# Decay differences of the late scan slots in two full-width VectorE operations, and the output-weight scaling kept on VectorE

**Trace summary.** The page is one execution under the profiler, slowest core; times in us unless marked ns, Lnnn a source line. Parts: engine busy times, 40 slices in busy tenths (PEclk is TensorE's granted clock), DMA queues, the critical chain, the costliest instruction groups (busy, mean ns, idle before and its releaser), DMA issues.

```text
span 475.8 us, 8567 instructions; the slowest of 8 cores (468.3 to 475.8 us)
## 1 busy us (share of the span) xinstructions
PE 399.7 (84%) x2892; PEld 281.2 (59%) x2892; DVE 396.1 (83%) x812; ACT 282.4 (59%) x669; POOL 300.3 (63%) x296
## 2 busy tenths in 40 slices
PE   6879788899999979899797887888989999345787
PEld 4445556576777656666575664756646666225556
DVE  3388788899998968999999999995868975992766
ACT  1468889898988865757555746763032233670512
POOL 1416458879778746867665866857694635687710
PEclk8788999999999979999998999998999999875879
DMA  7801173343423443412357412200090000100000
GB/s 195 283 3 50 24 118 60 80 99 64 97 68 85 105 118 65 111 55 83 90 142 253 123 48 84 72 0 2 26 354 20 2 0 1 29 21 1 3 1 11
DMA packets 20282, 36.26 MB, mean 76 GB/s; under 512 B 3856, under 2 KB 9744, under 8 KB 19472
## 3 DMA queue, kind: packets, MB, share of 16 engines
q1 hardware_dynamic: 20240, 35.73, 28.2%
HBM read 35.33 MB, written 0.39 MB: 75 GB/s over the span
## 4 chain that ended last, share of the span: by engine, by line
DVE 35%; PE 35%; issue 9%; ACT 9%; POOL 6%; DMA 4%; SPq 1%; DVEq 0%; POOLq 0%; ACTq 0%
PE bank L478 14%; DVE rel L1667 7%; DVE u L1676 5%; POOL OH L2310 3%; DVE yv L1702 3%; PE bank L759 3%; DVE ug L1584 3%; PE bank L549 2%; PE bank L593 2%; DMA bcp<-in_bcp 2%; PE bank L618 2%; DMA wB<-in_wob 2%; DVE gs L1656 2%; PE bank L627 2%; PE bank L583 2%
## 5 line engine op out<-in xcount | busy, mean ns | idle before, releaser
L478 PE MATMUL bank<-hTs,wA 128*128 128x512 bf16 x384 | 93.2, 380 | 15.0 <-DVE u L1676 15.0
L1676 DVE SCALAR_TENSOR_TENSOR u<-bank,chn,u 128x511 f32<-128x511 f32 (+2 forms) x96 | 71.2, 742 | 0.9
L478 PEld LDWEIGHTS bank<-hTs,wA 128*128 128x128 bf16 x384 | 36.9, 99 | 53.8 <-issue 20.9
L2184 POOL TENSOR_TENSOR yb<-yv,gs 128x512 f32<-128x512 f32 x31 | 39.5, 1273 | 26.6 <-DVE yv L1702 24.4
L2200 POOL TENSOR_TENSOR yb<-yb 128x512 bf16<-128x512 f32 x31 | 32.5, 1047 | 34.4 <-ACT ysq L1234 32.9
L549 PE MATMUL bank<-wB,yb 128*128 128x256 bf16 x384 | 50.1, 281 | 0.8 <-DVE yb L1721 0.8
L1221 ACT ACTIVATE bank<-rel 128x512 f32<-128x512 f32 x32 | 19.3, 602 | 43.3 <-DVE rel L1667 41.6
L618 PE MATMUL bank<-Mm,xbuf 128*128 128x128 f32 x256 | 36.5, 287 | 9.7 <-DVE yv L1702 7.9
L549 PEld LDWEIGHTS bank<-wB,yb 128*128 128x128 bf16 x384 | 38.0, 99 | 7.9 <-issue 1.3
L618 PEld LDWEIGHTS bank<-Mm,xbuf 128*128 128x128 f32 x256 | 32.4, 198 | 12.1 <-issue 6.1
L1193 ACT ACTIVATE xbuf<-bank,dtv 128x128 f32<-128x128 f32 x128 | 36.3, 373 | 5.2 <-PE bank L583 5.1
(11 more groups left out here) (281 smaller groups left out, 987.4 us busy)
## 6 DMA issues: line engine op xcount, KB each, us to landing
wA<-in_win SPq DMA_DIRECT2D x32, 256.0 KB, 5.9
csb<-csd SPq DMA_DIRECT2D x32, 256.0 KB, 5.2
wB<-in_wob SPq DMA_DIRECT2D x8, 512.0 KB, 7.1
w<-in_w SPq DMA_DIRECT2D x2, 1664.0 KB, 12.5
CB<-in_wbc SPq DMA_DIRECT2D x2, 1024.0 KB, 11.1
w<-in_w SPq DMA_DIRECT2D x1, 2048.0 KB, 13.4
yb<-in_wmod SPq DMA_DIRECT2D x4, 256.0 KB, 8.6
wbs<-in_wmod SPq DMA_DIRECT2D x1, 1024.0 KB, 6.7
```

Source lines behind the costliest of these rows:

```text
L478: last = nc.tensor.matmul(out, wpart(a, kt), hpart(c, kt), start=n == 0, stop=n == 5)
L1676: nc.vector.scalar_tensor_tensor(out=u[:, n % 2, d:S], in0=bank[0][:, 0:S - d], scalar=chn[:, hid, 3 - d:4 - d], in1=u[:, n % 2, d:S], op0 ...
L2184: nc.gpsimd.tensor_tensor(yb[:, n % 8, :], yv[:, n % 2, :], gs[:, n % 4, :], ALU.mult)\
```

**Timings so far.**

| | value |
|---|---|
| median of 3 runs | 479.48 us (476.13 to 480.02) |
| profiled execution, span of its slowest core | 475.8 us |
| spans of the 8 cores | 468.3 to 475.8 us |
| PE busy | 399.7 us (84%) |
| VectorE (DVE) busy | 396.1 us (83%) |
| GpSimd (POOL) busy | 300.3 us (63%) |
| ScalarE (ACT) busy | 282.4 us (59%) |
| slots 16 to 31, by the first and last start of `rel` on VectorE | 185.6 to 318.7 us |

**Task.**

```python
A = -jnp.exp(A_log)
dt = jax.nn.softplus(dt + dt_bias)
A_cum = jnp.cumsum(A * dt, axis=-1)              # per head, inside a chunk
Lmat = jnp.exp(segsum(Ac))                       # exp(cs[l] - cs[s]) for s <= l
Y_diag = jnp.einsum('bclhn,bcshn,bhcls,bcshd->bclhd', Cc, Bc, Lmat, Xc)
...
y = (Y_diag + Y_off).reshape(b, s, H, P) + D_res
h32 = y * jax.nn.silu(gate)
h32 = g * jax.lax.rsqrt(var + EPS)               # per group of heads
return norm_w * h32 @ out_proj_w.T
```

**Change tried.** From slot 16 on, `rel` is made by two VectorE operations of 512 columns with two tensors as sources: min(csb, cs) between taps 1 and 2, and then, in place, minus cs between taps 2 and 3. The value is the same: min(csb, cs) - cs = min(csb - cs, 0). `rel_done` now counts two steps for each late head, and the buffer of `csb` is free after the first of them. The scaling of the output weights is on VectorE in all slots, behind the first state step.

```diff
+        def rel_steps(n):
+            return n + 1 + max(0, n + 1 - BY_ACT)
...
-                        sp.wait_ge(q["rel_done"], n - 1)
+                        sp.wait_ge(q["rel_done"], rel_steps(n - 2))
...
-                    act.wait_ge(q["rel_done"], n + 1)
+                    act.wait_ge(q["rel_done"], rel_steps(n))
...
-                    if s >= BY_ACT:
-                        since("wo_scaled", n)
-                        act.wait_ge(d_wB[k % 2], 16 * (k // 2 + 1))
-                        nc.scalar.activation(wB[:, k % 2, m, :], wB[:, k % 2, m, :], ACT.Copy, scale=chn[:, h2[1], 6:7])\
-                            .then_inc(q["wo_scaled"], 1)
...
-                    for t in range(TB):
-                        last = nc.vector.tensor_scalar(rel[:, t * P:(t + 1) * P], csb[:, n % 2, t * P:(t + 1) * P],
-                                                       cs[:, t, hid:hid + 1], 0.0, ALU.subtract, ALU.min)
-                    last.then_inc(q["rel_done"], 1)
+                    tiles = "p (t n) -> p t n"
+                    own_sums = cs[:, :, hid:hid + 1].to_broadcast([P, TB, P])
+                    nc.vector.tensor_tensor(rel[:].rearrange(tiles, t=TB), csb[:, n % 2, :].rearrange(tiles, t=TB),
+                                            own_sums, ALU.min).then_inc(q["rel_done"], 1)
+
+                def subtracted():
+                    if s < BY_ACT or not h0:
+                        return
+                    n, hid = h0
+                    dve.wait_ge(q["rel_done"], BY_ACT + 2 * (n - BY_ACT) + 1)
+                    tiles = "p (t n) -> p t n"
+                    own_sums = cs[:, :, hid:hid + 1].to_broadcast([P, TB, P])
+                    nc.vector.tensor_tensor(rel[:].rearrange(tiles, t=TB), rel[:].rearrange(tiles, t=TB),
+                                            own_sums, ALU.subtract).then_inc(q["rel_done"], 1)
...
                 tap(2)
+                subtracted()
                 group_step(s, 2)
...
-                if h2 and s < BY_ACT:
+                if h2:
                     k, m = divmod(h2[0], HG)
```

**Predicted.** VectorE was taken to bound the late slots; 2.53 us added against 2.35 us removed, net put at +0.1 us a slot over 16 slots, hence +1 to +2 us and 480.5 us, range 473 to 486 us.

**Outcome.** The edit cost 0.85% of the run time.

The changed kernel is slower by 0.85%: 480.81 us (median of 16 runs, 478.65 to 483.49) against 477.01 us for the kernel before (median of 16). The ratio is 1.0085, with a 95% interval from 1.0063 to 1.0107. The profiled execution has a span of 479.3 us on its slowest core, core 0, against 475.8 us before.

What follows compares the result with a forecast made beforehand.

Steps and rivals of the forecast that it cites:

- VectorE bounds the late slots: Late slots: VectorE, busy 29.69 of 30 us, sets the pace, so its gain or loss goes nearly whole into the end.
- the min pays a contended price and the subtraction not: Late slot: min runs beside GpSimd's work, 1.30 us; subtraction starts when GpSimd waits for ScalarE, 0.67 us.
- the scaling costs 0.56 us: Late slots: the output-weight scaling adds 0.56 us a slot to VectorE, its mean in the early slots.
- the sum: VectorE per late slot: min, subtraction and scaling add 2.53 us against 2.35 us removed; +0.18 us, net put at +0.1 us.
- the same +1 to +2 us: Whole kernel: net +0.1 us a slot over 16 late slots, claimed to lengthen the time by +1 to +2 us.
- the Exp comes at about the same moment: ScalarE, late slots: Exp now waits for the subtraction behind tap 2, claimed to start about when it did before; no size.
- ScalarE has slack: Late slots: ScalarE, busy 18.05 of 30 us, loses the scaling but was claimed to have slack; no gain priced.
- The named way to the other side: Late slots: min unslowed by GpSimd, scaling 0.3 us; saves 0.7 us a slot, about 468 us; faster by over 1%: 0.17.

**Why the prediction was right in its range, and what it had wrong or left out.**

**The main cause.** The change made the kernel 0.85% slower (480.81 us against 477.01 us) because the two full-width VectorE operations, 0.68 us each by themselves, are held up by GpSimd until they take as long as the four they replace (2.33 us a slot for 2.35 us), and because the second of them ends later in the slot. The min starts while GpSimd multiplies `yb` and takes 1.42 us (median); the subtraction meets the end of CE and takes 0.83 us. The subtraction also stands behind one more convolution tap, so the Exp on ScalarE starts 0.57 us later. Moving the output-weight scaling off ScalarE shortens its chain of Exp, Square and Tanh by 0.40 us. What is left makes `xT`, VectorE's next step behind the Tanh, later, and the slot 0.16 us longer: 15 intervals of late slots (from 16 on) take 133.5 us and not 131.1 us. The other loss lies behind the last head, in the drain, from the last gate `gs` to the first sum into `x_sb`: there the scaling on VectorE costs 1.8 us on cores at full clock (13.7 us against 11.9 us).

Two runs show that the hold-up is what takes the gain away. With GpSimd's two products cut to 8 columns, and VectorE's stream untouched, both operations took 0.68 us and the late slots 121.1 us. With all work kept and only the min moved ahead of `yv`, the late slots took 122.9 us and the kernel 470.09 us, 1.6% faster than the kernel before.

**That VectorE bounds the late slots** was half right. It was busy for 29.69 of 30 us, but already in the kernel before `xT` started 0.10 us behind the end of the Tanh in every late slot, so ScalarE's chain was on the path too. With the scaling off VectorE and at the end of ScalarE's chain, VectorE had 0.34 us a slot less to do than in the changed kernel and the late slots took 133.3 us, no less. VectorE's work ahead of the Exp counts nearly in full; its work between Exp and `xT` counts where it outlasts the Tanh. It does with the four old operations, where the scaling alone took the late slots to 135.6 us.

**That the min pays a contended price and the subtraction not.** The min was put at 1.30 us and measured 1.42 us as a median, 1.51 us as a mean. The subtraction was put at 0.67 us and measured 0.83 us, since CE is itself delayed by the min (1.00 to 1.45 us) and so still runs when the subtraction starts. The mechanism was right for the min; for the subtraction it was wrong that GpSimd would be waiting. The two terms were short by 0.2 and 0.15 us.

**That the scaling costs 0.56 us**, its mean in the early slots, was too much: it measured 0.34 us at a point of the late slot where GpSimd is mostly waiting. And taking it off VectorE again did not make the late slots shorter.

**The agreement of the sum is in part luck.** Its three terms came to 1.507 + 0.826 + 0.337 = 2.67 us against a forecast of 2.53 us, which would be +0.3 us a slot; the slot grew by 0.16 us, against +0.1 us forecast, because the slot's end is set by the Exp and the Tanh and not by that sum. The forecast of 480.5 us also stood on 479.48 us, a median of 3 runs, where 16 runs give 477.01 us; from there the same +1 to +2 us gives 478 to 479 us. The measured step is +3.8 us by the medians, two to four times the forecast one, still within 1% and inside the range.

**That the Exp comes at about the same moment, and that ScalarE has slack,** are the steps that failed. ScalarE was busy 18.05 of 30 us, but the Exp came 0.57 us later in the slot and so that much nearer to `xT`. With only the two operations changed, and the scaling still between Exp and Square, the kernel took 485.22 us and VectorE stood idle 11.9 us before `xT`; with the scaling moved behind the Tanh it took 481.81 us and 5.9 us. So taking the scaling off ScalarE, which by itself makes the kernel 1.45% slower (484.88 us), is what keeps the two operations from costing 1.8%.

**What the sum left out** is the drain. It counted 16 slots and nothing behind them. In the last two slots no convolution fills VectorE, and the scaling stands between the products of the last heads and the last sums. With the scaling of the last two heads alone back on ScalarE the drain was 11.9 us on the cores at full clock, as in the kernel before, and 13.7 us in the changed kernel. The ratio to the kernel before was then 1.0043 and not 1.0085, though the intervals of the two overlap.

**The named way to the other side**, no hold-up by GpSimd, was priced at 0.7 us a slot and 468 us. It did not happen in the changed kernel, but the run that moved the min clear of GpSimd's product measured 0.7 us a slot and 470.09 us.

**What to carry to other kernels.**

Before an operation with two SBUF sources is placed on VectorE, look in the timeline at what GpSimd does in that very half microsecond; here the same instruction cost 0.68 or 1.42 us, and its place in the stream was worth more (10 us) than the rewrite itself. A share of busy time is not slack: ScalarE was 60% busy, and 0.5 us in the middle of its chain between two VectorE operations cost 5.9 us over 15 slots (139.2 us against 133.3 us, by its place alone). And when work is moved in a pipelined loop, price its last iterations apart, where nothing else covers it.

**What the runs showed of the hardware.**

A hold-up is a wait for what is left of the other engine's operation, and it stands inside the length of the held instruction, not as idle time in front of it. Whoever starts first is not slowed. The two rows of the changed kernel where the most was left:

```profile
218.49 1.28 POOL L2196 TENSOR_TENSOR yb<-yv,gs 128x512 f32<-128x512 f32 x1
218.67 1.64 DVE L1667 TENSOR_TENSOR rel<-csb,cs 128x512 f32<-128x512 f32 x1
```

GpSimd had 1.10 us left when the min started, and the min took 0.68 + 0.96 us. With 0.86 us left it took 0.68 + 0.73 us, with 0.33 us left 0.68 + 0.20 us (the min ahead of `yv`, at 195.57 us), and the subtraction, with 0.27 us of CE left, 0.68 + 0.14 us: each time what was left less some 0.13 us. On all eight cores of the changed kernel, over the 256 operations of the pair, this difference lies between 0.127 and 0.137 us. The other way round, GpSimd's CE started with 0.59 us of the min left and took 1.44 us for 1.00 us, while in the same kernel `yb`, which starts first, keeps its 1.27 us. VectorE's operations with a PSUM source (`yv`, the taps) take 0.74 us whatever GpSimd does.

The Trainium skill, SBUF — State Buffer, section "Who interferes with whom", states that a VectorE instruction with two SBUF inputs contends with a GpSimd instruction that reads SBUF, that one with at most one SBUF input outside the two-port modes does not, and that whoever issues first keeps the shared pair for the whole instruction. The trace agrees, with the numbers above, in both directions.

The four operations before were held up too. On the slowest core of that kernel 32 of the 64 ran beside no GpSimd operation and took 0.271 to 0.277 us each; the other 32, two in each slot, started while `yb` or CE ran and took 0.94 to 1.10 us. Four undisturbed would be 4 x 0.275 = 1.1 us, an estimate, and less than two of 0.68 us. Whether the old form ahead of `yv` would be better still wasn't tried.
